# A gated recurrence: the gate tile of chunk 3 in SBUF in place of PSUM

## The edit

The gate of chunk 3 moves to a tile `gate_s` in SBUF, one for all steps, where the argument of its tanh (`arg_s`) lies already. The sigmoid of chunk 3 writes it and the scan of chunk 3 reads it; chunks 0 to 2 keep theirs in PSUM. The clearing at the start has one memset fewer (seven in place of eight), and the constants that count VectorE's instructions and the clears follow.

```diff
-    REFILL, EDGE, BEFORE, DVE_STEP, LATE, MOST = 128, 63, 29, 18, (4, 5, 6, 7, 8), 6
+    REFILL, EDGE, BEFORE, DVE_STEP, LATE, MOST = 128, 63, 28, 18, (4, 5, 6, 7, 8), 6
...
+        gate_s = sb("gate_s", [P, 2 * B], fp32)
...
         def gate_pairs(slot, j):
-            return bank[slot // BLK][j][:, GATE_AT:GATE_AT + 2 * B]
+            return gate_s[:, :] if j == CH - 1 else bank[slot // BLK][j][:, GATE_AT:GATE_AT + 2 * B]
...
-            pe.wait_ge(aux_clear, 2 * CH)
+            pe.wait_ge(aux_clear, 2 * CH - 1)
...
             for parity in range(2):
-                for j in chunks:
+                for j in range(CH - 1):
                     dve.memset(gate_pairs(parity * BLK, j), 0.0).then_inc(aux_clear, 1)
+            dve.memset(gate_s[:], 0.0).then_inc(aux_clear, 1)
...
-            dve.wait_ge(aux_clear, 2 * CH)
+            dve.wait_ge(aux_clear, 2 * CH - 1)
```

## The computation

```python
Wh, Wz = W[:, :D], W[:, D:]
leak = 1.0 - alpha
def step(h, z_t):
    gate = jax.nn.sigmoid(h @ Wh.T + z_t @ Wz.T + b)
    h_new = jnp.tanh(h * leak + gate * z_t)
    return (h_new, h_new)
_, hs = jax.lax.scan(step, cond_1024, jnp.swapaxes(x, 0, 1))
return x + jnp.swapaxes(hs, 0, 1)
```

## Baseline

| what | value |
|---|---|
| time, median of 3 runs | 2212.66 us (2212.53 to 2213.39) |
| profiled execution, its own time | 2210.69 us |
| its span in the trace | 2208.7 us |
| TensorE (PE) busy | 2080.6 us, 94% |
| VectorE (DVE) busy | 1967.5 us, 89% |
| ScalarE (ACT) busy | 1203.6 us, 54% |
| GpSimd (POOL) busy | 330.1 us, 15% |
| granted TensorE clock | 9 tenths or more in all 40 slices |
| chain that ended last | PE 54%, DVE 35%, ACT 6%, issue 4% |

### Profiler output for the unedited kernel

How to read it: one execution, slowest core, us unless ns; L and a number is a source line. 1 busy time by engine, 2 the same in 40 slices (tenths; PEclk the granted TensorE clock), 3 DMA queues, 4 the chain that set the end, 5 groups by cost and what they waited for, 6 DMA issues and landing times.

```text
span 2208.7 us, 156118 instructions
## 1 busy us (share of the span) xinstructions
PE 2080.6 (94%) x63452; PEld 1982.8 (90%) x63452; DVE 1967.5 (89%) x17710; ACT 1203.6 (54%) x8449; POOL 330.1 (15%) x784
## 2 busy tenths in 40 slices
PE   9999999999999999999999999999999999999998
PEld 9898899898998989898988899898999898998988
DVE  8888888888888888888888888888888888888888
ACT  4555555555555555555555555555555555555555
POOL 3111111111111111111111111111111111111110
PEclk9999999999999999999999999999999999999999
DMA  2000000000000000000000000000000000000000
GB/s 62 18 23 14 23 23 14 23 14 23 24 14 24 19 18 23 14 23 23 14 23 14 23 24 14 24 19 19 23 14 24 23 14 23 14 23 24 14 19 13
DMA packets 20883, 45.65 MB, mean 21 GB/s; under 512 B 2753, under 2 KB 2881, under 8 KB 20161
## 3 DMA queue, kind: packets, MB, share of 16 engines
q1 hardware_dynamic: 19728, 35.66, 5.0%
q10 hardware_dynamic: 432, 0.02, 0.0%
HBM read 18.89 MB, written 16.78 MB: 16 GB/s over the span
## 4 chain that ended last, share of the span: by engine, by line
PE 54%; DVE 35%; ACT 6%; issue 4%; POOL 0%; POOLq 0%
PE bank L309 45%; DVE bank L527 14%; DVE bank L517 12%; PE bank L296 6%; ACT bank L421 6%; DVE arg_s L527 5%; DVE hist L483 3%; DVE hist L489 3%; PE bank L304 2%; PE bank L321 1%; PE bank L317 0%; ACT hist L427 0%; POOL ident L207 0%; POOLq L66 0%; POOL ident L200 0%
## 5 line engine op out<-in xcount | busy, mean ns | idle before, releaser
L309 PE MATMUL bank<-hist,wh_whole 128*128 128x24 bf16 x16384 | 1351.5, 174 | 123.4 <-DVE hist L489 123.4
L309 PEld LDWEIGHTS bank<-hist,wh_whole 128*128 128x128 bf16 x16384 | 1249.2, 97 | 221.1 <-DVE hist L489 198.2
L309 PE MATMUL bank<-hist,wh_rest 128*128 128x24 bf16 x16384 | 1336.7, 173 | 0.0
L309 PE MATMUL bank<-hist,wh_third 128*128 128x24 bf16 x16384 | 1336.7, 173 | 0.0
L309 PEld LDWEIGHTS bank<-hist,wh_rest 128*128 128x128 bf16 x16384 | 1260.5, 97 | 0.0
L309 PEld LDWEIGHTS bank<-hist,wh_third 128*128 128x128 bf16 x16384 | 1227.4, 96 | 0.1
L421 ACT ACTIVATE bank<-bank 128x8 f32<-128x8 f32 x4096 | 652.1, 162 | 956.5 <-DVE bank L517 941.9
L517 DVE TENSOR_REDUCE bank<-bank 128x8 f32<-128x24 f32 x4096 | 727.3, 192 | 234.8 <-PE bank L309 234.7
L489 DVE TENSOR_TENSOR hist<-hist 128x8 f32<-128x8 f32 x4092 | 612.5, 161 | 0.0
L483 DVE TENSOR_TENSOR hist<-hist 128x8 f32<-128x8 f32 x4092 | 583.2, 163 | 0.0
L527 DVE TENSOR_TENSOR_SCAN bank<-bank,zu 128x16 f32<-128x16 f32 x3072 | 492.5, 191 | 0.0
(11 more groups left out here) (32 smaller groups left out, 826.6 us busy)
## 6 DMA issues: line engine op xcount, KB each, us to landing
xpart<-x_dram SPq DMA_DIRECT2D x64, 256.0 KB, 3.1
y_dram<-ybuf SPq DMA_DIRECT2D x63, 256.0 KB, 2.0
wz_whole<-wz_dram SPq DMA_DIRECT2D x4, 256.0 KB, 4.8
wh_whole<-wh_dram SPq DMA_DIRECT2D x4, 256.0 KB, 6.6
y_dram<-ybuf SPq DMA_DIRECT2D x1, 240.0 KB, 2.0
alpha_s<-alpha_dram ACTq DMA_DIRECT2D x1, 2.0 KB, 3.2
hist<-h_dram ACTq DMA_DIRECT2D x1, 16.0 KB, 3.5
bias_s<-bias_dram ACTq DMA_DIRECT2D x1, 2.0 KB, 4.4
```

Of the source, the lines that this page charges most:

```text
L309: return pe.matmul(part_sets(slot, j), w_block("h", w, j, k), upper(hist[:, (slot - 1) % BODY, :, cols(k)]), start=False, stop=False, skip ...
```

## On the chip

Run time went up by 0.88%.

The change made the kernel slower: 2232.29 us (2231.80 to 2232.82) against 2213.02 us (2212.53 to 2213.86), a ratio of 1.0088 with an interval of 1.0077 to 1.0098. That is 19.3 us, or 18.8 ns in each of the 1,024 steps, and it lies above the upper end of the forecast range, 2230 us.

What follows compares the result with a forecast made beforehand. The prediction took each of 1,024 steps as bound by a chain from chunk 3's sigmoid and scan to chunk 0's third part, then TensorE. Sigmoid +15 ns, scan -10 ns: net +5 ns, about +5 us, 2217.5 us, range 2202 to 2230.

Steps and rivals of the forecast that it cites:

- Both ends of the tile on the path: Chunk 3's sigmoid sets its scan's start by some 0.05 us; chunk 0's third part starts 0.11 us after the scan.
- the loss would outweigh the gain: Per step, time added to chunk 3's sigmoid exceeds time saved after its scan: net +5 ns; slower by over 0.2%: chance 0.47.
- The sigmoid's price: Chunk 3's sigmoid on ScalarE: writing SBUF instead of PSUM adds 15 ns per step, 162 ns against a tanh's 177.
- The scan's gain: Chunk 3's scan on VectorE: at most 29 ns come off with its gate in SBUF; third part follows 10 ns sooner.
- The rival without the scan's gain: Chunk 3's scan gets no faster, so the sigmoid's full 15 ns count: 2228 us; no separate chance given.
- The rival for not slower: Chunk 3's scan frees VectorE by 29 ns, sigmoid stays 162: third part 20 ns earlier, 2192 us; no separate chance given.

## Looking back

### Why the prediction was wrong

**The main cause.** The sigmoid of chunk 3 takes 179 ns when it writes SBUF, against 162 ns into PSUM. The VectorE scan of chunk 3 waits for it, and right behind that scan VectorE computes the third part of chunk 0's new state, for which TensorE waits to begin the next step. 17 ns times 1,024 steps is 17.4 us of the 19.3 us measured; the other 2 us are about what the kernel lost with the scan's read alone moved (2.2 us), and how that loss comes about stays open. With the sigmoid's write alone moved to SBUF, the scan still reading PSUM, the kernel took 2231.33 us against 2213.07 us, 18.3 us more. With the same move made for chunk 1 in place of chunk 3, it took 2213.03 us: nothing lost. There the sigmoid is done 0.09 us before its scan starts, and only 0.03 to 0.04 us of that are needed.

The Trainium skill, "ScalarE: Activation LUTs", section "Step-by-step: what each stage is for", says that ScalarE writes PSUM sooner than SBUF and should be given PSUM as its destination where there is a choice. The trace agrees, with 162 ns for the sigmoid into PSUM and 179 ns into SBUF.

**Both ends of the tile on the path: right.** The prediction read from the start times that the sigmoid, and not VectorE, sets the scan's start. The scan moved with the sigmoid, from 0.11 to 0.13 us behind the subtraction ahead of it. That the loss would outweigh the gain was forecast too; the size was not, +5 us against +19.3 us.

**The sigmoid's price: right, 2 ns short.** It was put at 15 ns, from a tanh that reads PSUM and writes SBUF (177 ns). It is 17 ns.

**The scan's gain: this step failed.** The prediction let the third part follow 10 ns sooner, because the scan, 190 ns with its gate in PSUM, was held against a subtraction of 161 ns whose operands all lie in SBUF. Nothing came off. With the gate in SBUF the scan took 192 ns, the third part started 0.10 to 0.11 us behind the scan's start in both kernels, and with the scan's read alone moved the kernel took 2215.22 us, 2.2 us more than before and not less. Nor did the scan of chunk 1 become shorter with its gate in SBUF: in one step of each trace it took 186 ns before (start 1002.27 us) and 190 ns with the gate moved (start 1003.28 us). The 29 ns between scan and subtraction therefore do not come from PSUM; whether they belong to the operation or to its 16 columns, no run parts. Of the sum, +15 and -10 ns, the first term was 17 ns and the second no gain but, by the kernel with the read alone moved, a loss of about 2 ns in a step; together that is the 19 ns measured. The rival without the scan's gain, 2228 us, was the right mechanism, and the range, which ended at 2230 us, should have reached further above it.

The Trainium skill, "VectorE: DVE Perf Modes", section "The TRN2 errata — SBUF-src ops pay a fixed extra latency per instruction", has VectorE's cost at 58 cycles plus the columns from SBUF and 120 plus the columns from PSUM, at 0.96 GHz; by that the scan would become about 65 ns shorter, an estimate from that page. The trace disagrees for this scan, whose other operand was in SBUF all along: 190 ns before, 192 after. The measurement decides.

**The rival for not slower, 2192 us: fell.** It wanted a sigmoid that stays at 162 ns and a scan that frees VectorE 29 ns sooner; neither came.

### What to carry to other kernels

When a tile moves between PSUM and SBUF, price its writer and its reader each by the same kind of operation in both places, and give no credit for a difference between two different operations. Then ask which of the two ends has slack: moved alone, the slower write cost 18.3 us on the gate for which VectorE waits, and together with the read it cost nothing on a gate that is ready 0.09 us before its scan. ScalarE, busy for only 54% of the span, can still set the length of every step.

### What the runs showed that had not been expected

Whether VectorE's scan takes its gate from PSUM or from SBUF, with its other operand in SBUF, hardly matters to its time: 190 ns against 192 to 193 ns with the destination in SBUF, and in one step of chunk 1, with the destination in PSUM, 186 against 190 ns.

The wait that cost most of the 19 us appears in no list of idle time. The chain of work that ended last shows VectorE alone in this place, from the second part of chunk 0 to the third, and then TensorE's next step (start us, us, what):

```profile
1003.92 0.08 DVE hist L484
1004.00 0.15 DVE arg_s L529
1004.16 0.07 DVE hist L490
1004.23 0.05 issue
1004.28 0.84 PE bank L310 x26
```

VectorE's subtraction is still writing its result (1003.84 to 1004.01) while the scan waits for the sigmoid until 1003.97, so the engine counts as busy: its busy time rose by 21.5 us, from 1967.5 to 1989.0, though no instruction of it became slower by more than a few ns, and the idle time ahead of the scan is 0.0 in both traces. Where instructions of an engine overlap, as here, such a wait is seen by holding the start of the waiting instruction against the end of what releases it, and against the usual distance between starts.
